# Attention scores from two fp16 pieces in two 64-row tiles, unrolled, with three score banks and division on GpSimd

**Profile.** One profiled execution on the slowest core, in us unless ns is written; L12 is line 12 of the kernel. 1 busy time (PEld: TensorE's weight loads), 2 busy tenths in 40 slices (PEclk: granted clock), 3 DMA queues, 4 the chain that ended last, 5 costly groups with the idle time before them and its releaser, 6 DMA issues. The chain is left out here.

```text
span 1890.4 us, 38455 instructions
## 1 busy us (share of the span) xinstructions
PE 1752.6 (93%) x9772; PEld 822.8 (44%) x9773; DVE 1308.7 (69%) x2262; ACT 1119.8 (59%) x2031; POOL 391.7 (21%) x797
## 2 busy tenths in 40 slices
PE   6988999999999999999999999999875889999992
PEld 2421322222222222222222222222764789999992
DVE  4668888888888888888888888870548456444462
ACT  2421777777777777777777777779327434444440
POOL 6030111111111001111111111110000455555561
PEclk9975999999999999999999999999878899999997
DMA  4563000020003000300030000000341222222224
GB/s 135 114 145 92 9 10 10 6 40 7 9 9 42 9 9 9 42 9 9 9 42 9 9 9 9 1 1 1 101 144 40 38 32 36 39 38 38 36 37 146
DMA packets 74849, 72.34 MB, mean 38 GB/s; under 512 B 19090, under 2 KB 67522, under 8 KB 74802
## 3 DMA queue, kind: packets, MB, share of 16 engines
q1 hardware_dynamic: 57330, 54.34, 11.9%
q0 software_dynamic: 17472, 17.42, 5.5%
HBM read 44.99 MB, written 26.05 MB: 38 GB/s over the span
## 5 line engine op out<-in xcount | busy, mean ns | idle before, releaser
L693 DVE TENSOR_REDUCE half_max<-ps_sweep 128x1 f32<-128x1024 f32 x768 | 904.7, 1220 | 201.5 <-PE ps_sweep L571 195.8
L667 ACT ACTIVATE probs<-ps_score 128x512 f32<-128x512 f32 x1488 | 808.1, 595 | 301.2 <-PE ps_score L559 301.2
L559 PE MATMUL ps_score<-q_pieces,k_pieces 99*128 (+1 forms) x1488 | 484.0, 385 | 1.8 <-ACT probs L667 1.6
L571 PE MATMUL ps_sweep<-k_pieces,q_pieces 96*128 (+1 forms) x1536 | 420.8, 394 | 12.7 <-DVE half_max L693 5.7
L584 PE MATMUL ps_out<-probs,v_group 128*32 128x512 f32 x3072 | 409.5, 605 | 3.0 <-ACT probs L667 0.6
L559 PEld LDWEIGHTS ps_score<-q_pieces,k_pieces 99*128 (+1 forms) x1488 | 119.4, 96 | 516.7 <-issue 438.9
L524 POOL COPY v_group<-v_all 128x64 f32 (+1 forms) x384 | 88.5, 237 | 909.1 <-PE ps_out L584 909.1
L571 PEld LDWEIGHTS ps_sweep<-k_pieces,q_pieces 96*128 (+1 forms) x1536 | 145.7, 98 | 226.7 <-DVE half_max L693 48.7
L1414 ACT ACTIVATE mixed_all<-ps_h 128x768 f32 (+1 forms) x71 | 57.5, 810 | 212.0 <-PE ps_h L1323 212.0
L1322 PE MATMUL ps_h<-e_x_t_a,mixed_all 128*128 128x128 f32 x852 | 167.5, 278 | 2.8 <-DVE e_x_t_b L1435 2.0
L1331 PE MATMUL ps_y<-w_all,mixed_all 128*128 x852 | 155.0, 332 | 12.7 <-issue 9.9
(11 more groups left out here) (261 smaller groups left out, 1189.5 us busy)
## 6 DMA issues: line engine op xcount, KB each, us to landing
qk_parts<-qk_parts_sb SPq DMA_DIRECT2D x24, 384.0 KB, 3.0
k_pieces<-qk_parts SPq DMA_DIRECT2D x36, 256.0 KB, 8.8
q_pieces<-qk_parts SPq DMA_DIRECT2D x144, 64.0 KB, 2.5
w_all<-in_w_dram SPq DMA_DIRECT2D x8, 576.0 KB, 8.2
expert_sums<-zero_rows SPq DMA_DIRECT2D x1, 3072.0 KB, 11.1
x_rows<-x SPq DMA_DIRECT2D x8, 384.0 KB, 2.6
w_a<-in_w_dram SPq DMA_DIRECT2D x8, 384.0 KB
f_sums<-expert_sums SPq DMA_DIRECT2D x8, 384.0 KB, 7.3
```

The lines of the kernel that those rows point to most:

```text
L559: nc.tensor.matmul(score_bank(i, kt, h), k6[0:KR + MR, ds((i // QC) % 2, 1), h, kt * P:(kt + 1) * P].rearrange("p a n -> p (a n)"), q6[0:K ...
L571: ins = nc.tensor.matmul(ps_sweep[half][:, c * CW:(c + 1) * CW], q6[0:KR, ds(i % 4, 1), h, t * P:(t + 1) * P].rearrange("p a n -> p (a n)" ...
L667: nc.scalar.activation(probs[:, kt % 2, h, :], score_bank(i, kt, h), ACT.Exp, scale=SCALE).then_inc(score_slots, 1)
L693: nc.vector.tensor_reduce(half_max[:, kt, half:half + 1], ps_sweep[half][:], AX.X, ALU.max).then_inc(sweep_slots, 1)
```

**Starting point.**

| what | value |
|---|---|
| time, median of 3 runs | 1894.72 us (1893.43 to 1903.74) |
| the profiled execution | 1892.17 us, span 1890.4 us |
| mean granted clock of TensorE | 0.958 of full speed |
| PE busy (TensorE) | 1752.6 us, 93% |
| DVE busy (VectorE) | 1308.7 us, 69% |
| ACT busy (ScalarE) | 1119.8 us, 59% |
| POOL busy (GpSimd) | 391.7 us, 21% |
| scores (line 559) on PE | 1488 matmuls, 484.0 us |
| sweeps (line 571) on PE | 1536 matmuls, 420.8 us |
| weighted sums (line 584) on PE | 3072 matmuls, 409.5 us |
| exp (line 667) on ACT | 1488 calls, 808.1 us |
| reductions (line 693) on DVE | 768 calls, 904.7 us |
| first sweep, last exp | start at 122.6 us and 1321.8 us |

**Task.**

```python
qkv = x @ w_qkv                       # x: (2, 2048, 192)
q, k, v = jnp.split(qkv, 3, axis=2)   # 12 heads of 16
attn_score = jnp.einsum('binh,bjnh->bijn', q, k) * scale
attn_weight = jax.nn.softmax(attn_score, axis=2)
out = jnp.einsum('bijn,bjnh->binh', attn_weight, k)
return out.reshape(B, S, W) @ w_out
```

**Patch.** A score now comes from two fp16 pieces of each operand, three products in 48 rows (plus two rows for the maximum), after scaling the weights of queries and keys by powers of two that a short chain works out from the weights. Heads 0 and 2 of a group lie in rows 0 to 63 of the array, heads 1 and 3 in rows 64 to 127. There are three score banks; the bank of the spread sums is gone, and the turned maximum takes a slot of the sweep's banks. Half of a tile's sweep stands before the weighted sum and half after the last score; consecutive tiles of a sweep alternate between the row halves, and the sweep runs 5 tiles ahead. The values lie with their ones in one tensor, so GpSimd copies none; it divides by the sums, which a DMA spreads through DRAM. The last rounds no longer borrow the sweep's banks. The loops over steps are unrolled on all engines.

```diff
-Q_PIECE = [0, 0, 0, 1, 1, 2]
-K_PIECE = [0, 1, 2, 0, 1, 0]
+Q_PIECE = [0, 0, 1]
+K_PIECE = [0, 1, 0]
 KR = len(Q_PIECE) * D
-MR = 3
+MR = 2
+KM = KR + MR
+PAIRS = HG // 2
+HALF_ROWS = P // 2
+QK_UP = 2.0 ** 8
+MAX_UNIT = 2.0 ** 15
...
+                    then(v.tensor_reduce(dst[:], w[:].rearrange("p (s n) -> p s n", s=2), AX.X, ALU.max,
+                                         apply_absolute_value=True))
+                v.tensor_tensor(wm_a[0:CB], wm_a[0:CB], wm_b[:], ALU.max).then_inc(w_max_ready, 1)
+                dve.wait_ge(w_max_turned, 1)
+                then(v.tensor_reduce(wm[:], ps_v[1][0:1, 0:2 * P].rearrange("p (s n) -> p s n", s=2), AX.X, ALU.max))
...
+                for s in range(2):
+                    cols = slice(s * C, (s + 1) * C)
+                    v.tensor_scalar(wqs_a[:, cols], wqk_a[:, cols], wscale[:, s:s + 1], None, ALU.mult).then_inc(w_scaled, 1)
+                    v.tensor_scalar(wqs_b[:, cols], wqk_b[:, cols], wscale[0:CB, s:s + 1], None, ALU.mult).then_inc(w_scaled, 1)
...
                 def cut(i, r):
-                    dve.wait_ge(piece3, 3 * i)
                     for m in range(3):
                         dve.wait_ge(piece1, 3 * i + m + 1)
-                        nc.vector.tensor_tensor(rem[:, m, :], ps_qk[m][:], parts[:, r, m, 0, :],
-                                                ALU.subtract).then_inc(rem1, 1)
-                    for m in range(3):
-                        dve.wait_ge(piece2, 3 * i + m + 1)
-                        nc.vector.tensor_tensor(parts[:, r, m, 2, :], rem[:, m, :], parts[:, r, m, 1, :],
-                                                ALU.subtract).then_inc(piece3, 1)
+                        nc.vector.tensor_tensor(parts[:, r, m, 1, :], ps_qk[m][:], parts[:, r, m, 0, :],
+                                                ALU.subtract).then_inc(piece2, 1)
...
-    SWEEP = 2 * KT
     HALF = S // 2
-    LEAD = KT // 2
+    LEAD = 5
+    RING = 3
...
-        ps_score = [ps(f"ps_score{k}", [P, CW]) for k in range(2)]
+        ps_score = [ps(f"ps_score{k}", [P, CW]) for k in range(RING)]
         ps_sweep = [ps(f"ps_sweep{k}", [P, HALF]) for k in range(2)]
         ps_out = ps("ps_out", [P, CW])
-        ps_misc = ps("ps_misc", [P, CW])
...
+        def pieces(buf, which, h, n, cols):
+            r0 = (h % 2) * HALF_ROWS
+            return buf[r0:r0 + n, which, h // 2, cols]
...
+                def invert_sums(m):
+                    sp.wait_ge(out_copied, m + 1)
+                    for h in range(HG):
+                        sp.dma_start(sums[32 * h:32 * (h + 1), :], mixed[32 * h + D:32 * h + D + 1, :]).then_inc(sums_in, 16)
+                    sp.wait_ge(inv_ready, m + 1)
+                    sp.dma_start(g.inv_rows[m % 2], inv[:]).then_inc(inv_out, 16)
+                    sp.wait_ge(inv_out, 16 * (m + 1))
+                    if m >= 1:
+                        sp.wait_ge(normed, m)
+                    for h in range(HG):
+                        row = g.inv_rows[m % 2, 32 * h:32 * (h + 1)].rearrange("(a p) n -> a (p n)", a=1)
+                        sp.dma_start(inv_rows[32 * h:32 * h + D, :], row.to_broadcast([D, CW])).then_inc(inv_back, 16)
...
+                def normalise(i):
+                    pool.wait_ge(inv_back, 64 * (i + 1))
+                    pool.tensor_tensor(g.mixed[:, i // QC, (i % QC) * CW:(i % QC + 1) * CW], mixed[:], inv_rows[:],
+                                       ALU.mult).then_inc(normed, 1)
...
                 def score(i, kt, h):
                     u = i * TURN + kt * HG + h
...
+                    if u >= RING:
+                        pe.wait_ge(exped, u - RING + 1)
+                    nc.tensor.matmul(ps_score[u % RING][:], pieces(k6, (i // QC) % 2, h, KM, slice(kt * P, (kt + 1) * P)),
+                                     pieces(q6, i % 4, h, KM, slice(0, CW)), start=True, stop=True).then_inc(scored, 1)
+                def sweep(i, tile, half):
+                    h, t = tile // (KT // 2) * 2 + tile % 2, tile // 2 % CT
+                    n = swept_before(i, tile, half)
+                    if n >= 2:
+                        pe.wait_ge(sweep_done, n - 1)
+                    for c in range(2):
+                        k0 = half * HALF + c * CW
+                        ins = nc.tensor.matmul(ps_sweep[n % 2][:, c * CW:(c + 1) * CW],
+                                               pieces(q6, i % 4, h, KR, slice(t * P, (t + 1) * P)),
+                                               pieces(k6, (i // QC) % 2, h, KR, slice(k0, k0 + CW)), start=True, stop=True)
+                    ins.then_inc(swept, 1)
+                def turn_max(i):
+                    n = turned_before(i)
+                    pe.wait_ge(max_ready, i + 1)
+                    pe.wait_ge(sweep_done, n - 1)
+                    nc.tensor.transpose(ps_sweep[n % 2][0:KT, 0:P], row_max[:], g.ident[:]).then_inc(swept, 1)
                 def mix(i, kt):
...
+                    pe.wait_ge(exped, i * TURN + (kt + 1) * HG)
+                    if kt == 0 and i:
                         pe.wait_ge(out_copied, i)
+                    b, h0 = i // STEPS_B, (i // QC) % (NG // B) * HG
                     for h in range(HG):
...
+                        ins = nc.tensor.matmul(ps_out[32 * h:32 * (h + 1), :], g.v[:, b * TB + kt, h0 + h, :],
+                                               probs[:, kt % 2, h, :], start=(kt == 0), stop=(kt == KT - 1))
+                    ins.then_inc(weighed, 1)
+                def first_sweep(i):
+                    pe.wait_ge(g.q_in[i % 4], 96 * (i // 4 + 1))
+                    pe.wait_ge(g.k_in[i // QC % 2], 96 * (i // QC // 2 + 1))
+                def turn(i):
+                    pe.wait_ge(m_in, 64 * (i + 1))
                     for kt in range(KT):
-                        early = 4 if roomy(i, kt) else 2
-                        for h in range(early):
+                        later, tile = (i + 1, kt + LEAD) if kt < KT - LEAD else (i + 2, kt - (KT - LEAD))
+                        if tile == 0 and later < STEPS:
+                            first_sweep(later)
+                        for h in range(2):
                             score(i, kt, h)
+                        if later < STEPS:
+                            sweep(later, tile, 0)
                         if kt > 0:
                             mix(i, kt - 1)
-                        elif not first:
+                        elif i:
                             mix(i - 1, KT - 1)
-                        for h in range(early, HG):
+                        for h in range(2, HG):
                             score(i, kt, h)
...
+                        if later < STEPS:
+                            sweep(later, tile, 1)
+                        if tile == 0 and later > i + 1 and i + 1 < STEPS:
                             turn_max(i + 1)
-                pe.wait_ge(k_in, 96)
-                pe.wait_ge(q_in, 96)
-                for kt in range(KT):
-                    sweep(0, kt)
-                pe.wait_ge(q_in, 192)
-                for kt in range(LEAD):
-                    sweep(1, kt)
-                    if kt == 1:
+                pe.wait_ge(g.unit_in, 32)
+                first_sweep(0)
+                for tile in range(KT):
+                    for half in range(2):
+                        sweep(0, tile, half)
+                first_sweep(1)
+                for tile in range(LEAD):
+                    for half in range(2):
+                        sweep(1, tile, half)
+                    if tile == 0:
                         turn_max(0)
...
+                for i in range(STEPS):
+                    turn(i)
...
-                        act.wait_ge(prob_slots, i * KT + kt + 1)
+                        if i * KT + kt >= 2:
+                            act.wait_ge(weighed, i * KT + kt - 1)
                         for h in range(HG):
...
+                            u = i * TURN + kt * HG + h
+                            act.wait_ge(scored, u + 1)
+                            nc.scalar.activation(probs[:, kt % 2, h, :], ps_score[u % RING][:], ACT.Exp,
+                                                 scale=SCALE / QK_UP).then_inc(exped, 1)
```

More of the change, by code:

```diff
@@ L70, with heads_of @@
     pass
+def heads_of(parts, s):
+    return parts.rearrange("(a s r) n -> s r a n", s=2, r=D)[s]
 def start_k(sp, g, gg):
@@ L76, in start_k @@
     col = (gg // (NG // B)) * S
[L77 to L80, removed]
+    for s in range(2):
+        for n, part in enumerate(K_PIECE):
+            r0 = s * HALF_ROWS + n * D
+            sp.dma_start(g.k6[r0:r0 + D, gg % 2], heads_of(g.qk_parts[part, row:row + HG * D, col:col + S], s)
+                         ).then_inc(g.k_in[gg % 2], 16)
 def start_q(sp, g, i):
@@ L86, in start_q @@
     col = (i // STEPS_B) * S + (i % QC) * CW
[L87 to L90, removed]
+    for s in range(2):
+        for n, part in enumerate(Q_PIECE):
+            r0 = s * HALF_ROWS + n * D
```

(182 more changed lines are left out.)

203 lines of the change are left out of this document (81 added, 122 removed).

**Predicted.** The prediction took a TensorE-ScalarE loop, 2.97 us a round, to bound the attention stage. Gains of 76 us in 363 rounds and 7 at the start, less some 9 at the end, net about 75: 1818 us, range 1755 to 1850.

**Effect.** The edit saved 3.8% of the run time.

The changed kernel takes 1838.87 us (median of 10 runs, 1818.01 to 1852.05) against 1904.42 us for the kernel before on the same chips (1892.11 to 1923.83): the ratio is 0.962, 95% interval 0.957 to 0.968. The ratios given here leave out executions over 1.5% above the fastest of their kernel, so they are not quite those of the medians. The two profiled executions have spans of 1818.6 and 1890.4 us, 71.8 us apart. Executions of either of these two kernels spread by some 30 us.

A forecast was written before the change was run, and what follows sets the result against it.

The forecast's parts named there:

- A loop sets the round, not a full engine: Attention stage: a loop between TensorE and ScalarE bounds it; one key-tile round is 0.46 + 1.00 + 0.42 + 1.09 = 2.97 us.
- Three banks let the second score start an exp earlier; the half sweep put behind it takes part of that back: Attention rounds: second score starts about half a microsecond earlier, half sweep precedes the sum; rounds 2.67 and 2.83 us, mean 2.75.
- Only the first term shortens through the banks, and the rest is unchanged: Attention loop: only the 0.46 us from exp to weighted sum shortens, to about 0.16 or 0.32 us; the rest is unchanged.
- the first term: Attention round: 0.46 us from the end of head 3's exp, through the next tile's second score, to the weighted sum's start.
- The prediction's 0.16 us from exp to sum: Attention round: estimated wait from exp to weighted sum where score and sweep lie in different row halves and overlap, else 0.32.
- 363 rounds gain 0.21 us each, 76 us: Attention rounds with sweeps: 363 of them gain 0.21 us each, 76 us in all.
- Seven us gained at the start by sweeping three tiles less ahead, about nine given back at the end: Attention's ends: three fewer tiles swept ahead save 7 us; 24 last rounds of about 2.0 become 21 of about 2.67, some 9 more.
- The prediction's own terms for the end: Last attention rounds, without borrowed sweep banks: 24 of about 2.0 us become 21 of about 2.67, given as some 9 us more.
- The first stage even: First stage: scaling the weights costs a few microseconds, and the dropped third piece gives back as much.
- The clock as the way to slower: Steady rounds: less TensorE work could bring clock 0.50, rounds over 4 us, kernel near 2350 us; chance of slower 0.07.

**Why the prediction was right.**

The forecast gain was about 75 us; the traces are 71.8 us apart and the medians 65.6. The main cause of the gain is the third score bank. With it alone added to a kernel that keeps all the rest of the change and has the sweep last, a steady round falls from 2.88 to 2.56 us. With two banks the changed kernel takes longer than the one before (1982.07 us, ratio 1.042, with the sweep last, or 2022.58 us with half of it ahead of the sum), but the first of these times also holds a first stage 30 us longer and stretches at a clock of 0.50; its rounds at full clock, 2.88 us, are a little shorter than the 2.97 before. No run has three banks with the six products in 96 rows. There TensorE itself would need about 2.74 us a round, an estimate from rows of the kernel before (two scores start 0.44 us ahead of the four sweep matmuls, at 801.46 and 801.90, these 0.86 ahead of the next scores, and the sum takes 1.00; 0.88 + 0.86 + 1.00), so what the third bank is worth without the row halves stays open.

- *A loop sets the round, not a full engine.* The prediction summed a round of the kernel before to 2.97 us: a score that waited for the last exp, the weighted sum, the wait for the next score's exp, two exps. Right: the same terms with the measured first one, 0.10 or 0.32 us, give the changed kernel's rounds, 0.10 + 1.00 + 0.42 + 1.09 = 2.61 and 0.32 + 1.00 + 0.42 + 1.09 = 2.83 us. Single matmuls were not shortened by having half the rows (387 ns against 385).
- *Three banks let the second score start an exp earlier; the half sweep put behind it takes part of that back.* Right. Predicted were rounds of 2.67 and 2.83 us in turn, measured 2.61 and 2.83. Exchanging the first two heads in every second round, so that score and half sweep always lie in opposite row halves, made all rounds 2.61 us; always in the same half, all were 2.82. With the whole sweep last they were 2.56. So the half sweep moved ahead costs 0.16 us a round on average (2.72 less 2.56), and at this place the row halves make that cost 0.05 instead of 0.26 in every second round.
- *Only the first term shortens through the banks, and the rest is unchanged.* This step missed the loops. Unrolling alone, in the kernel before, took a round from 2.97 to 2.89 us and the time to 1874.6 us (ratio 0.986, interval 0.977 to 0.996): the second score's weights load followed the exp after 0.13 us in the loop and after some 0.05 without it. The prediction's 0.16 us from exp to sum in every second round, which it took from no row, was also 0.06 too long. That is not shown to be the same thing: the sum starts 0.53 us after the half sweep in both kinds of round, and 0.05 us after the exp where no half sweep stands ahead of it. Per steady round the parts are -0.08 (loops), -0.32 (third bank), +0.16 (half sweep ahead): 2.97 becomes 2.73, where 2.72 was measured.
- *363 rounds gain 0.21 us each, 76 us.* Measured is about the same, partly by luck. First exp to last sweep takes 67.6 us less, with three more rounds in it; at 2.97 us for each of those, 76.5 us. Steady rounds gained 0.25 us, more than forecast, as the first term came out shorter. But the long round that ends a step stayed (3.69 us before, 3.68 after), so over whole steps the gain is 0.23 us a round, and the changed kernel's first rounds ran at a clock of 0.50, four of them in 16.9 us. Neither was priced.
- *Seven us gained at the start by sweeping three tiles less ahead, about nine given back at the end.* Measured 8.7 and 4.2 us: most of the last rounds took 2.56 us, not 2.67, as with no sweep left the sum followed the exp after 0.05 us, and the 24 last rounds before took 50.6 us, not 48. The prediction's own terms for the end give 8 us, not nine.
- *The first stage even.* Right: the first sweep starts at 121.6 us against 122.6; the weights' scaling and the dropped piece were not measured apart.
- *The clock as the way to slower.* It didn't hit the changed kernel's steady rounds in its profile (granted clock 1.00), but the price was right: rounds at 0.50 took over 4 us. Both kernels with the whole sweep last had such stretches in mid-stage. The executions of the changed kernel without a trace had mean granted clocks down to 0.941, against 0.953 in the traced one, so some of them may have had them too.

The Trainium skill, page "TensorEngine Tiling (Array Packing)", section "PSUM Bottleneck", says that tiling speeds up TensorE but not the reading of PSUM by other engines. The traces agree: two exps, which read PSUM, took 1.09 us before and after the change, and with two banks and the sweep last the round was 2.88 us with the two row halves and 2.89 without them.

**What to carry to other kernels.**

When an engine that is 93% busy stands in a loop with another, add up one round from the trace, wait by wait, before pricing its work: here half the rows and two tiles side by side were worth nothing until a third bank took one exp out of the loop. Work that nobody waits for makes rounds shorter behind the loop's next link than ahead of it (2.56 us against 2.72 here), but try both: with all of it behind, a longer wait came at the end of each step, the clock fell in some stretches, and the time was no better (1827.2 against 1838.87 us). Where a loop's waits lie on the path, try writing the loop out (0.08 us a round here). Look at the granted clock of each stretch before comparing two kernels by time alone.

**What was not expected of the hardware.**

The float32 matmuls of the first stage start slow, and for how long differs from one execution to the next by up to 65 us. Rows of one line from 40 to 100 us: first, with a window, the kernel with score and half sweep always in opposite halves, whose first sweep started at 151.6 us, then the changed kernel, 121.6 us.

```profile
L274 PE MATMUL ps_qk<-x_t_a,wqk_scaled_a 128*128 128x512 f32 x18 | 18.7, 1141 | 0.0
```

```profile
70.00:80.00 10.00, 10.00 (x18) 3.74 (x18) 2.38 (x4) 1.79 (x3) 0.00 (x0) 1.00 0.15 52
```

```profile
L274 PE MATMUL ps_qk<-x_t_a,wqk_scaled_a 128*128 128x512 f32 x32 | 18.0, 645 | 0.0
```

The same matmuls take 1141 ns against 645. The clock of 1.00 in the window is no measurement. A trace records the clock from its first stretch at 1.00 on, which begins at 102.4 us in the first of these executions and at 37.9 in the second, and a window without a record reads 1.00. In all eight traces of this case these matmuls take about 1140 ns on average before that point and 645 behind it. The point lies at 37 or 38, 61, 82 or 102 us, and the first sweep starts at 122 or 123, 132 or 133, 142 or 152 us to match. That fits the lower level of the clock, at which a weighted sum took 1.94 us against 1.06, but no record shows the level there. What makes the clock rise early or late stays open; it costs up to 30 us an execution. How much of the spread between executions without a trace it makes is not shown.

In steady rounds the granted clock can also fall: with two banks and the sweep last it read 1.00 from 810 to 820 us, when TensorE was busy 9.71 of 10 us, and 0.50 from 830 to 860. Both kernels with row halves and the whole sweep last had such stretches, seven in all between 250 and 1235 us; the traces of the other six kernels had none there. Each of the seven began within 1.2 us of the start of the matmul that turns the maximum at the end of a step, for which TensorE had waited 1.0 us for VectorE, as here, where the clock fell at 825.9 us:

```profile
824.86 0.27 PE L591 MATMUL ps_sweep<-ident,row_max 128*16 128x128 f32 x1 [1.04 <-DVE half_max L676]
```

In the steady rounds of the other six that wait was 0.28 us or less. But the two kernels have the long one 44 times, so it does not bring the fall on every time, and no run changes the wait alone: that it is the cause is not shown.
